# Rolling halves of segment sums over two column strips, and adjacency stores issued by SyncE

### What is the reference?

```python
edge_index = jnp.stack([src, dst])
x = _layernorm(x + _L0_gnn_ref(x, edge_attr_128, src, dst, ...))   # agg = segment_sum(edge_attr_128, dst)
x = _layernorm(x + _L1_gnn_ref(x, edge_index, ...))                # agg = segment_sum(x[src], dst)
x = _layernorm(x + _L2_gnn_ref(x, edge_index, ...))                # the same sum, divided by the counts
x = _layernorm(x + _L3_gnn_ref(x, edge_index, edge_attr_16, ...))  # attention; segment_sum(edge_attr_16, dst)
```

### What was edited?

On TensorE, a window now first sums its 16 features. Its rows follow in two halves of two chunks: the first half alternates, chunk by chunk, with the second half of the window before, whose sums lie in another strip of 32 columns. The signal that a window is summed is given after its second half, so within the next window. SyncE, not ScalarE, issues the seven stores of a block, each behind the load of a window.

```diff
-            with sp.Fori(1, NLW // RING) as v:
+            def store_part(t, s, n):
+
+                if n == 0:
+                    sp.wait_ge(key_copied, 2 + NU * (t + 1))
+                sp.dma_start(block_part(t, n), part_a[s][:, QS * n:QS * (n + 1), :].rearrange("p q w -> p (q w)")
+                             ).then_inc(adj_stored[s], 16)
+
+            with sp.Fori(1, 2 * BUILD_AT) as v:
                 for i in range(RING):
                     load_window(RING * v + i, i)
-            for w in range(NLW // RING * RING, NLW):
+            LOADED = 2 * LB * BUILD_AT + RING - 1
+            for w in range(2 * LB * BUILD_AT, LOADED + 2 * LB):
                 load_window(w, w % RING)
+            with sp.Fori(0, NP // 2) as u:
+                for s in range(2):
+                    for n in range(2 * LB):
+                        load_window(LOADED + 2 * LB * (2 * u + s + 1) + n, (LOADED + n) % RING)
+                        if n < SL:
+                            store_part(2 * u + s, s, n)
+            assert LOADED + 2 * LB * NP + SL == NLW
+            for n in range(SL):
+                load_window(LOADED + 2 * LB * NP + n, (LOADED + n) % RING)
+                store_part(NP - 1, (NP - 1) % 2, n)
...
-                    if n % 2 and not (first and s == 0):
-                        store_part(t - 1, 1 - s, n // 2)
...
-            for n in range(SL):
-                store_part(NP - 1, 0, n)
...
-            def window(w, v, i, pair, s, t=None, n=0):
-
+            def rows_chunk(i, s, c):
+                return pe.matmul(ps_w[s][LO * i:LO * (i + 1), 0:P], onehot_l[i // 2][:, c, i % 2, :], packed[i][:, c, :],
+                                 start=(c == 0), stop=(c == CH - 1))
+
+            def window(w, v, i, pair, s, t=None, n=0, first=False):
+
+                before, at = ((i - 1, s) if i else (LB - 1, 1 - s))
                 pe.wait_ge(onehot_ready, pair + 1)
-                pe.wait_ge(*arrived0(i, v))
-                to = ps_w[s][LO * i:LO * (i + 1), :]
-                for c in range(CH):
-                    pe.matmul(to[:, 0:P], onehot_l[i // 2][:, c, i % 2, :], packed[i][:, c, :], start=(c == 0), stop=(c == CH - 1))
                 pe.wait_ge(ea_ready, w + 1)
                 for c in range(CH):
-                    mm = pe.matmul(to[:, P:P + NSUM], onehot_l[i // 2][:, c, i % 2, :], ea_one[:, i, c, :],
-                                   start=(c == 0), stop=(c == CH - 1))
-                mm.then_inc(group_summed, 1)
+                    pe.matmul(ps_w[s][LO * i:LO * (i + 1), P:P + NSUM], onehot_l[i // 2][:, c, i % 2, :], ea_one[:, i, c, :],
+                              start=(c == 0), stop=(c == CH - 1))
+                pe.wait_ge(*arrived0(i, v))
+                for c in range(CH // 2):
+                    if not first:
+                        mm = rows_chunk(before, at, CH // 2 + c)
+                        if c == CH // 2 - 1:
+                            mm.then_inc(group_summed, 1)
+                    rows_chunk(i, s, c)
...
                 for n in range(2):
                     window(NLW - 2 + n, 2 * DOUBLES, n, LPAIRS - 1, 0)
+                for c in range(CH // 2, CH):
+                    mm = rows_chunk(1, 0, c)
+                mm.then_inc(group_summed, 1)
```

More of the change, by code:

```diff
@@ L1145, in copy_agg @@
                 act.activation(agg[0:n, s, :], ps_w[s][0:n, :], ACT.Copy).then_inc(agg_copied, 1)
[L1147 to L1152, removed]
             def copy_block(t, v, s, first):
@@ L1561, in double_block @@
                     for i in range(LB):
-                        window(2 * LB * d + LB * s + i, 2 * d + s, i, 4 * d + 2 * s + i // 2, s, t, 2 * (LB * s + i))
+                        window(2 * LB * d + LB * s + i, 2 * d + s, i, 4 * d + 2 * s + i // 2, s, t, 2 * (LB * s + i),
+                               first and s == 0 and i == 0)
                     if not (first and s == 0):
```

### What does the profiler show before the change?

How to read it: one execution, slowest core, us unless ns; L and a number is a source line. 1 busy time by engine, 2 the same in 40 slices (tenths; PEclk the granted TensorE clock), 3 DMA queues, 4 the chain that set the end, 5 groups by cost and what they waited for, 6 DMA issues and landing times.

```text
span 3218.3 us, 60502 instructions
## 1 busy us (share of the span) xinstructions
PE 2427.0 (75%) x17774; PEld 1953.4 (61%) x17775; DVE 1537.8 (48%) x3513; ACT 828.1 (26%) x1251; POOL 1407.1 (44%) x1502
## 2 busy tenths in 40 slices
PE   3799989899999953999969993899602177777765
PEld 2677777688688832888858882233201166666644
DVE  5676767533211164333343334787791033333367
ACT  0088778645100041000010000344301000000043
POOL 4622222123000021212214346777777777777775
PEclk9899999999899965999989996899855555555577
DMA  5589999922888716888869995444435344444311
GB/s 161 143 261 290 294 282 290 299 73 66 265 281 282 232 45 210 266 269 267 266 194 290 287 287 160 131 138 137 132 95 180 105 107 107 107 107 106 97 38 42
DMA packets 437649, 594.53 MB, mean 185 GB/s; under 512 B 156263, under 2 KB 286516, under 8 KB 437046
## 3 DMA queue, kind: packets, MB, share of 16 engines
q1 hardware_dynamic: 254379, 386.03, 39.9%
q10 hardware_dynamic: 132995, 132.97, 13.0%
q0 software_dynamic: 50208, 74.70, 9.5%
HBM read 460.05 MB, written 133.83 MB: 185 GB/s over the span
## 4 chain that ended last, share of the span: by engine, by line
PE 41%; POOL 25%; DMA 13%; issue 12%; ACT 4%; DVE 3%; SPq 1%; ACTq 1%; DVEq 0%; POOLq 0%
POOL rows L947 23%; PE ps L1659 22%; DMA slices<-adjacency 4%; PE ps L1539 3%; PE ps L1530 2%; PE ps L1600 2%; ACT wide L1164 2%; ACT slices L1164 2%; DMA x_rows<-yb 2%; DMA adjacency<-wide 2%; DMA adjacency<-slices 1%; PE ps L1814 1%; PE ps L1725 1%; PE ps L1726 1%; PE ps L1696 1%
## 5 line engine op out<-in xcount | busy, mean ns | idle before, releaser
L947 POOL DMA_INDIRECT rows<-x_rows,src_i x832 | 834.9, 1003 | 256.5 <-issue 248.5
L1659 PE MATMUL ps<-slices,wide 128*128 128x250 f16 x7350 | 829.1, 271 | 45.6 <-DMA slices<-adjacency 45.1
L1659 PEld LDWEIGHTS ps<-slices,wide 128*128 128x128 f16 x7350 | 715.8, 98 | 134.8 <-issue 23.3
L1600 PE MATMUL ps<-sums_b,rows 128*128 128x57 f32 x800 | 195.1, 423 | 236.1 <-DMA rows<-x_rows,src_i 162.9
L1600 PEld LDWEIGHTS ps<-sums_b,rows 128*128 128x128 f32 x800 | 178.1, 328 | 253.1 <-issue 136.8
L982 POOL TENSOR_TENSOR ea_one<-ea,ones 128x64 f32<-128x64 f32 x250 | 127.5, 511 | 416.2 <-DMA ea<-in_edge_attr 388.1
L1539 PE MATMUL ps<-rows,sums_b 128*32 128x128 f32 x2000 | 274.9, 283 | 13.8 <-DMA ea<-in_edge_attr 8.2
L2329 DVE TENSOR_TENSOR wide<-wide,ps 128x57 f32 x416 | 89.5, 215 | 356.0 <-PE ps L1600 327.5
L1600 PE MATMUL ps<-sums_b,slices 128*128 128x57 f32 x864 | 205.3, 418 | 70.0 <-DVE sums_b L2317 70.0
L1539 PEld LDWEIGHTS ps<-rows,sums_b 128*32 128x32 f32 x2000 | 204.0, 112 | 62.5 <-issue 52.3
L1600 PEld LDWEIGHTS ps<-sums_b,slices 128*128 128x128 f32 x864 | 196.4, 333 | 70.4 <-DVE sums_b L2317 70.4
(11 more groups left out here) (387 smaller groups left out, 3540.5 us busy)
## 6 DMA issues: line engine op xcount, KB each, us to landing
slices<-adjacency SPq DMA_DIRECT2D x525, 437.5 KB, 5.4
rows<-in_edge_attr SPq DMA_DIRECT2D x250, 256.0 KB
adjacency<-wide ACTq DMA_DIRECT2D x91, 437.5 KB, 4.2
adjacency<-slices ACTq DMA_DIRECT2D x84, 437.5 KB, 4.2
x_of_edges<-rows SPq DMA_DIRECT2D x108, 256.0 KB
slices<-x_of_edges ACTq DMA_DIRECT2D x108, 256.0 KB
rows<-x_rows,src_i POOLq DMA_INDIRECT x832
xb<-x_rows SPq DMA_DIRECT2D x100, 125.0 KB
```

The costliest lines, as they stand in the source:

```text
L947: pool.indirect_dma_start(out=packed[i][:, c, :], out_offset=None, in_=table, in_offset=bass.IndirectOffsetOnAxis(ap=rows_of, axis=0)).the ...
L1600: mm = pe.matmul(ps_a[i][:, width * h:width * (h + 1)], of[:, n, :], weighted[:, i, n, :, :].rearrange("p h w -> p (h w)"), start=(c == 0) ...
L1659: mm = pe.matmul(ps_d[b], high_low[:, part, QS * s + q, :], slices[:, s, PN * q:PN * (q + 1)], start=(s == 0 and q == 0 and part == 0), st ...
```

### How fast was the old version?

| what | value |
|---|---|
| median of 3 runs | 3210.55 us (3205.38 to 3211.77) |
| profiled execution: its own time, its span | 3219.91 us, 3218.3 us |
| PE, PEld, DVE, ACT, POOL busy over the span | 2427.0, 1953.4, 1537.8, 828.1, 1407.1 us |
| stretch 200 to 600 us: PE, PEld, DVE, ACT, POOL busy | 365.02, 292.10, 278.11, 321.65, 87.09 us |
| the same stretch: granted TensorE clock, DMA share, rate | 1.00, 0.92, 288 GB/s |
| stores of adjacency blocks (448,000 bytes each) | 175, median 4.2 us from issue to landing |

### What was expected?

It took a loop of ScalarE copies, TensorE work and a store's landing to bound the adjacency-block passes, with SyncE nearly full; +0.8 us x 25 = +20 us, less some 8 us, gave +12 us: 3222 us, range 3184 to 3254.

### Faster or slower?

Change in run time: +1.1%.

The changed kernel takes 3243.4 us (3241.03 to 3249.9, 4 runs) against 3207.97 us (4 runs) for the kernel before: a ratio of 1.0109, 95% interval 1.0089 to 1.0129, or 35 us slower. The rows of these two kernels come from one profiled execution of each, which took 3249.9 and 3219.91 us.

The account below looks back on a forecast made before the run.

Parts of the forecast that it names:

- the late release of the rolling halves: A window's buffer is freed only within the next window, taking about a window from the loads' lead; no time given.
- SyncE is nearly full, 19.9 us a pass: In the adjacency-block passes, SyncE's window loads (16.3 us) plus seven stores (3.6 us) exceed the 19.1 us pass.
- The prediction's way to faster: Register load, 0.27 us at its shortest, shortens when stores and loads share a queue: about 18.2 us a pass, 3188 us.
- The last store's landing stays on the path: A block's last store goes out behind a load of rows, about a microsecond later, so the wait for landing stays.
- The overlap of the strips shortens a window's rows: On TensorE, full overlap cuts a window's 0.99 us of row sums by at most half, up to 3.5 us a pass.
- The gain of 1 to 1.5 us a pass: Part of TensorE's up to 3.5 us a pass counted as gain, because nearly full ScalarE then sets the pace.
- The end of the stage was to give 8 us: At the end of the adjacency-block stage, a burst of stores no longer delays the last loads: some 8 us gained.

### Why was the prediction right in its direction and wrong in its size?

The prediction was 3222 us, 12 us above its reference of 3210 us, with a range up to 3254 us. Slower was right, but by luck: the term that made it slower, SyncE too full to issue the stores, is a gain when it is run alone. The measured step is 35 us, nearly three times as large, and what makes it is a step that the prediction named and gave no time.

**The main cause is the late release of the rolling halves, which the prediction put at nothing: this is the step that failed.** A window is reported as summed only within the next one, so a buffer of rows is loaded again later, and SyncE's last store of a block, which stands behind such a load, goes out later too. With nothing but the stores moved to SyncE, the kernel runs at a ratio of 0.9924 to the kernel before; with the report also put one window later, and TensorE's work unchanged, at 1.0029. That is 34 us at a clock of 1.00 (21 to 45 us by the intervals): the passes over eight windows go from 18.1 to 19.35 us, because the last store of a block goes out 15.2 instead of 13.9 us after the start of a block, and the next block waits again for it to land. With ScalarE's stores left in place, the late release alone costs a ratio of 1.0069, or 22 us. The prediction said that it "takes about a window from the lead of the loads" and let no time follow from it. It also overlooked that the same signal frees ScalarE's copy of a summed tile: ScalarE waited for it 33.9 of 380 us with the late release and 0.3 us without. How much of the 34 us comes through the loads and how much through this copy is not shown.

**SyncE is nearly full, 19.9 us a pass: wrong, and of the wrong sign.** The sum counted eight loads of about 2.0 us, with a register load of 0.99 us in each, and added seven stores. Its 2.0 us were also read short: from the issue of one window's rows to the issue of the next the same rows have 2.53 us, and 2.0 us is only the part from the window's second issue on. In every variant that ran, with SyncE's stores or without, the register load took 0.27 us in the median, and in the changed kernel a load with a store took 1.97 us. So the cost was a property of the schedule before and not of the instruction; on what it hangs is open. With SyncE's stores as the only change the kernel took 3181.67 us against 3201.25 us, a gain of 24 us by the ratio of 0.9924. The prediction's way to faster had a pass of 18.2 us, and this half of the change took 18.12 us; but its reason was that the register load shortens when stores and loads share a queue, and with only the late release, where ScalarE kept the stores, it shortened as well. And it was TensorE that a block then waited for.

**The last store's landing stays on the path: right for the whole change**, and by the runs because of the late release. In the changed kernel a block still waits for a landing of 3.80 us. The prediction's reason, that SyncE issues the last store about a microsecond later in the pass, does not hold: with SyncE's stores alone it went out 1.0 us earlier (13.9 against 14.9 us after the start of a block), and a block waits for TensorE instead.

**The overlap of the strips shortens a window's rows: right as a mechanism.** A window took TensorE 0.81 us instead of 1.24 us, so 0.43 us of the at most 0.5 us came. The gain of 1 to 1.5 us a pass did not come: even at full clock a pass takes 19.38 us, before 19.1 us, with the landing of the store on its path. What the overlap did bring is a TensorE that is busy 308 instead of 365 of 400 us, and a granted clock that fell below 1.00 in 14 of 22 passes. All four kernels with overlapped strips had less than 1.00 from 200 to 600 us (0.89 to 0.98), all four without had 1.00. The passes with the lower clock take 20.49 us, the others 19.38 us: 14 x 1.11 us = 15.5 us. With two more matmuls in each window the clock went from 0.94 to 0.98 and the slow passes from 14 to 5, but the added work took most of the gain back.

**Ahead of the blocks the prediction saw nothing.** The first unit of the first block comes 13.1 us later. Most of it is the new order: the 16 features stand first, so TensorE's rows wait for GpSimd's copy (TensorE waited 35.3 us for it from 60 to 155 us, before 14.7 us). With the features moved behind the rows the first unit came 1.5 us later than before.

**The end of the stage was to give 8 us: wrong.** From the last unit to the last window it is 24.3 us, before 23.9 us.

The account, by the profiled executions, of the 38.2 us by which the windows end later:

- moving the stores to SyncE: -22.1 us (627.1 against 649.2 us);
- the late release on top: +30.1 us (657.2 against 627.1 us);
- the rest of the rolling halves: +30.2 us (687.4 against 657.2 us), of which 12.1 us lie ahead of the first unit and about 15.5 us in the passes at the lower clock.

By the ratios the three are -24, +34 and +26 us, which makes the measured 35 us within their noise. The late release is thus the largest single cost that one change by itself shows, but not all of the loss: with the stores left on ScalarE, the rolling halves cost 52 us (by the ratio of 1.0162), of which the late release alone makes 22 us. The share of the lower clock is read from the passes of one trace; no run took the clock's fall away at no cost, so it is the least certain term. The whole profiled executions differ by 30 us, so some 8 us come back behind the windows; where is open.

### What carries over to other kernels?

A pipelining step that keeps an operand in use for longer spends a buffer: count the loads, the stores and the copies that hang on its release before counting what the engine saves. Split a change into its parts where it has two: here one part gained 24 us and the other lost more than twice that, and the sum shows neither. And do not multiply a sequencer instruction's median from one schedule into another without its minimum beside it, when the two are 0.99 and 0.27 us.

### What did the runs show of the hardware?

- Matmuls of 32 output columns into two neighbouring strips, issued in turn, overlapped almost fully: seven float32 matmuls took 0.60 us where eight in one strip took 1.06 us. The Trainium skill says of such packing, in TensorE: Matmul & The Clock Gate (Part 3: Packing small matmuls), that one runs "multiple matmuls concurrently in the same array"; the trace agrees.
- Loads and stores issued by SyncE alone moved 303 GB/s at a DMA share of 0.94; issued by SyncE and ScalarE, 288 GB/s at 0.92. The Trainium skill (Trainium Kernel Development and Optimization, Key Constraints) has it that several issuing engines share the same 16 DMA engines and save only issue time; the trace agrees in so far as the rate did not fall when the second issuer was given up.
- A register load of SyncE took 0.27 us in the median in seven kernels, at DMA rates of 265 to 303 GB/s, and 0.99 us in one, at 288 GB/s, with the same source. What lengthened it there is open.
- Passes of one loop in one execution differed in the granted clock: 14 of 22 had stretches at 1.2 GHz and 8 had none. Eight matmuls took 1.75 us in such a stretch and 1.05 us outside it.
